# Last expert group over four banks, other tile groups, and keys evicted by one DVE addition

## The edit

- The first expert layer takes tiles in groups of 3, 3 and 2 (13, 13 and 11 blocks; before 15 and 15), the second in groups of 5 and 3 (12 and 10 blocks; before 11 and 11).
- Each lane's list of stages is given as one path of front and back halves (`PATHS`, the same order of tiles as before).
- In the last group (`tail`) the sorted rows of blocks 0 to 3 are made by products of the normalised tiles with 0/1 matrices, which DVE makes by comparing slot numbers with 0 to 511. Blocks 4 to 9 still come by scatter and fetch, four transposes to a bank. Buffers of the lanes, idle by then, hold rows, hidden values and two more weight slots (`WTAIL` is 5), and blocks rotate over four banks. The gather of the second bias and its addition to X are moved ahead of the blocks.
- Before a softmax or causal linear attention the four key evictions with bias on ACT are one DVE addition of 128x512.
- The strings of order are written anew.

```diff
-GROUPS3 = ((0, 1, 2, 3), (4, 5, 6, 7))
-GROUPS6 = ((0, 1, 2, 3), (4, 5, 6, 7))
-BLOCKS_MAX = 15
-PART = 5
-PARTS = 3
+GROUPS3 = ((0, 1, 2), (3, 4, 5), (6, 7))
+GROUPS6 = ((0, 1, 2, 3, 4), (5, 6, 7))
+BLOCKS_MAX = 18
+CUTS = (0, 2, 7)
 YRING = 4
 GRING = 4
 WRING = 3
+WTAIL = 5
+TAIL_BANKS = (6, 7, 0, 2)
+PART_BANKS = (4, 5, 1, 3)
+DIRECT = ((0, 2), (2, 4))
+FETCHED = ((4, 8), (8, 12))
 LANES = 3
...
+        tail = F6["groups"][-1]
+        flat = [lane["p"].rearrange("p i g q -> p (i g q)") for lane in lanes]
+        tail_xT = flat[0][:, 0:12 * 128]
+        tail_h = [hidden[:, 0].rearrange("p a b -> p (a b)")[:, 0:HID6], hidden[:, 1].rearrange("p a b -> p (a b)")[:, 0:HID6],
+                  flat[0][:, 1536:1536 + HID6], flat[1][:, 1028:1028 + HID6]]
+        tail_w = [w_ring[:, 0], w_ring[:, 1], w_ring[:, 2], flat[1][:, 0:2 * HID6 + C6], flat[2][:, 0:2 * HID6 + C6]]
+        place = [lanes[j % 3]["hi_v"][:, 512 * (j // 3):512 * (j // 3) + 512] for j in range(tail["n"])]
+        tail_parts = [*DIRECT, *((a, min(b, tail["nb"])) for a, b in FETCHED)]
+
+        def weight_slot(g, b):
+
+
+            m = g["m"] + b
+            if g is not tail:
+                return w_ring[:, m % WRING], w_in[m % WRING], m // WRING + 1
+            i = b % WTAIL
+            return tail_w[i], w_in[i], b // WTAIL + 1 + (len(range(i, g["m"], WRING)) if i < WRING else 0)
+
...
+                ahead = WTAIL if g is tail else WRING
+                for b in range(ahead):
                     weights(f, g, b)
...
+            if g is tail:
+
+                for j, t in enumerate(g["tiles"]):
+                    gather = g["gather"] + j
+                    e.wait_ge(F3["acc_ready"], gather - GRING + 1)
+                    e.indirect_dma_start(y_in[:, gather % GRING, 1, :], None, ins["b2"],
+                                         bass.IndirectOffsetOnAxis(ap=g["expert"][:, j:j + 1], axis=0)
+                                         ).then_inc(y_gathered[gather % GRING], 16)
+                    yield
...
+            e.wait_ge(*at(s, "k_out"))
+            e.tensor_tensor(s["qk"][:, NG:2 * NG, :], PS[:, b0, :].rearrange("p (g q) -> p g q", g=NG),
+                            s["w"]["bqk"][:, NG:2 * NG].unsqueeze(2).to_broadcast([128, NG, T]), ALU.add).then_inc(up(s, "k_ready"), 1)
+            yield
...
+            if g is tail:
+
+
+                e.wait_ge(iota_ready, 1)
+                for a, b in DIRECT:
+                    cols = slice(128 * a, 128 * b)
+                    for j in range(n):
+                        e.tensor_scalar(place[j][:, cols], iota512[:, cols], g["slot_f"][:, 0, j:j + 1], None,
+                                        ALU.is_equal).then_inc(placed, 1)
+                    yield
+                for j, t in enumerate(g["tiles"]):
+                    ring = (g["gather"] + j) % GRING
+                    e.wait_ge(y_gathered[ring], 16 * (gathers_before(g["gather"] + j) + 1))
+                    e.tensor_tensor(X[:, t, :], y_in[:, ring, 1, :], X[:, t, :], ALU.add).then_inc(f["stage_added"], 1)
+                yield
...
-            for out_key, ready, a, bank in (("q_out", "q_ready", 0, b1), ("k_out", "k_ready", NG, b0)):
-                e.wait_ge(*at(s, out_key))
-                for g in range(NG):
-                    last = e.activation(s["qk"][:, a + g, :], PS[:, bank, g * T:(g + 1) * T], ACT.Identity,
-                                        bias=s["w"]["bqk"][:, a + g:a + g + 1])
-                last.then_inc(up(s, ready), 1)
-                yield
+            e.wait_ge(*at(s, "q_out"))
+            for g in range(NG):
+                last = e.activation(s["qk"][:, g, :], PS[:, b1, g * T:(g + 1) * T], ACT.Identity,
+                                    bias=s["w"]["bqk"][:, g:g + 1])
+            last.then_inc(up(s, "q_ready"), 1)
+            yield
...
+        def act_tail(e, f, g):
+
+
+            def part(i):
+                a, b = tail_parts[i]
+                e.wait_ge(part_out, i + 1)
+                e.activation(tail_xT[:, 128 * a:128 * b], PS[:, PART_BANKS[i], 0:128 * (b - a)], ACT.Copy).then_inc(part_ready, 1)
+
+            part(0)
+            yield
+            part(1)
+            yield
+            for b in range(g["nb"] + 2):
+                m = g["m"] + b
+                if b in (4, 8):
+                    part(b // 4 + 1)
+                    yield
+                if b < g["nb"] and m % 2 == 0:
+                    yield from act_relu(e, f, m, TAIL_BANKS[b % 4], tail_h[b % 4], *weight_slot(g, b))
+                if b >= 2:
+                    yield from act_y(e, f, m - 2, TAIL_BANKS[(b - 2) % 4])
+
...
+                if g is tail:
+                    e.wait_ge(part_ready, 1 + next(i for i, (_, end) in enumerate(tail_parts) if b < end))
+                    e.wait_ge(f["y_ready"], g["m"] + max(b - 3, 0))
+                    bank, rows = TAIL_BANKS[b % 4], tail_xT[:, 128 * b:128 * b + 128]
+                else:
+                    e.wait_ge(f["xb_ready"], m + 1)
+                    bank, rows = bank_of(m), xbT[:, m % 2, :]
                 for at in range(0, HID6, 128):
-                    last = e.matmul(PS[:, bank_of(m), at:at + T], w[:, at:at + 128], xbT[:, m % 2, :], start=True, stop=True)
+                    last = e.matmul(PS[:, bank, at:at + T], w[:, at:at + 128], rows, start=True, stop=True)
...
+            def direct(i):
+
+
+                a, b = tail_parts[i]
+                e.wait_ge(placed, g["n"] * (i + 1))
+                for j, t in enumerate(g["tiles"]):
+                    last = e.matmul(PS[:, PART_BANKS[i], 0:128 * (b - a)], xn_all[:, t, :], place[j][:, 128 * a:128 * b],
+                                    start=(j == 0), stop=(j == g["n"] - 1))
+                last.then_inc(part_out, 1)
+
+            def fetched(i):
+
+                a, b = tail_parts[i]
+                k = i - len(DIRECT)
+                e.wait_ge(rows_in[k], 16 * len([q for _, q in groups if len(parts_of(q)) > k]))
+                for c in range(a, b):
+                    last = e.transpose(PS[:, PART_BANKS[i], 128 * (c - a):128 * (c - a + 1)], xb_in[:, c, :], ident)
+                last.then_inc(part_out, 1)
+
+            if g is tail:
+                direct(0)
+                yield
+                direct(1)
+                yield
+                for b in range(g["nb"] + 2):
+                    if b in (4, 8):
+                        fetched(b // 4 + 1)
+                        yield
+                    if b < g["nb"]:
+                        up(b)
+                        yield
+                    if b >= 2:
+                        down(b - 2)
+                        yield
+                return
```

More of the change, by code:

```diff
@@ new lines @@
+        "2232020300332202212020010200003000031110130303322013031212211030301121033130101012301122322011300302"
+        "0223021103032233200221031013120332123131122002233111201010130332331133323333313231312130030103223033"
+        "0303232000020200203013201210112321022300222220223222100203131211031131213131020030113012001201330330"
+        "0003003100000203010320022232101300220213223210320300001330001331000103212333112323313233132133313013"
+        "0232323333321033033011202212301011101132011213120203111300020303021103012230330120002023220300202000"
@@ L66 @@
+        "0023321112223200030123212313000132100013310001001032021233322222222020233030030110002201112120200211"
+        "0101233300101323231233103101033133312002200202003003003010101212200100112201123120000102110011302210"
+        "0021222022322222222301011122222200020123221211121112311111223322231132331012133133133333333333333333"
+        "333333313230333"
     ),
     "act": (
-        "0010221201000002201120200101201120212201221021010102212001002022010010002201221200211112012202201022"
-        "1001200111031000021300330133333330313033131331033333333311311331313333313113331133133331122020020102"
@@ L84 @@
-GROUPS3 = ((0, 1, 2, 3), (4, 5, 6, 7))
-GROUPS6 = ((0, 1, 2, 3), (4, 5, 6, 7))
-BLOCKS_MAX = 15
-PART = 5
-PARTS = 3
+        "0020102112210010212012020102010201001202121111021220200010011100121012020102120120110120202102130201"
+        "2210120100210211220320213313030231330312033033333023023231203003131031313303131303233230313203213303"
+        "2021021011022101003201221122101020012201202022122123010331233220323303033130303130302130303100020323"
+        "0133203033100130233023030312301332303032302102102120112021103101212201101211200012221030332113030003"
@@ L89 @@
+        "0202320323003130312331300321302302323023033003132313203032310230130320201021021201202120200110202111"
+        "0003011200202100221011011001021102202303322012332303303233021130230320312332313023202312133013233203"
+        "130323133231332312121210211212113333333333333231333333333333"
+    ),
+}
+GROUPS3 = ((0, 1, 2), (3, 4, 5), (6, 7))
+GROUPS6 = ((0, 1, 2, 3, 4), (5, 6, 7))
+BLOCKS_MAX = 18
+CUTS = (0, 2, 7)
 YRING = 4
@@ L91 @@
 WRING = 3
+WTAIL = 5
[3 more added lines that the diff above has]
```

(109 more changed lines are left out.)

48 lines of the change are left out of this document (18 added, 30 removed).

## The program it belongs to

```python
x = x + L0_attn(ln(x))            # causal softmax attention, 16 heads of 8, LoRA weights
x = x + L0_xattn(ln(x), ctx, ctx) # causal linear attention, elu features
x = x + L0_ffn(ln(x))             # 8 experts, top 2, hidden 256: (silu(x g) * (x u)) down
x = x + L1_attn(ln(x))            # linear attention, 16 heads of 64 (kernel: "wide")
x = x + L1_xattn(ln(x), ctx, mask)# softmax attention with a mask, 16 heads of 8 ("cross")

def L1_ffn(x):                    # 8 experts, top 1, hidden 512
    top_idx = argmax(x @ gate_w.T + gate_b + expert_bias)
    for e in range(8):
        h = relu(x @ w1[e] + b1[e])
        out += (top_idx == e) * (h @ w2[e] + b2[e])
x = x + L1_ffn(ln(x))
```

## Baseline

| | value |
|---|---|
| median of three runs | 632.4 us (628.13 to 633.19) |
| profiled execution, its own time | 629.7 us |
| span of that execution | 627.9 us |
| mean granted TensorE clock | 0.864 |
| PE busy | 489.2 us (78%) |
| DVE busy | 365.4 us (58%) |
| ACT busy | 232.7 us (37%) |
| POOL busy | 125.3 us (20%) |

### One profiled run, no edit

The page is one execution under the profiler, slowest core; times in us unless marked ns, Lnnn a source line. Parts: engine busy times, 40 slices in busy tenths (PEclk is TensorE's granted clock), DMA queues, the critical chain, the costliest instruction groups (busy, mean ns, idle before and its releaser), DMA issues.

```text
span 627.9 us, 10650 instructions
## 1 busy us (share of the span) xinstructions
PE 489.2 (78%) x3904; PEld 375.4 (60%) x3904; DVE 365.4 (58%) x1065; ACT 232.7 (37%) x662; POOL 125.3 (20%) x235
## 2 busy tenths in 40 slices
PE   3897689887778888599989988698979999515660
PEld 1655566656547766456767666566748797314550
DVE  2665685675866555689756665787673766221111
ACT  1325422334244335144535344355254553301220
POOL 5100211102420100345201011701221020520004
PEclk9969866777787789799989999899698999757995
DMA  9900000000005234100133331100051332133441
GB/s 298 367 20 3 1 1 2 1 1 1 27 21 156 95 114 120 28 17 27 48 104 112 112 98 46 31 1 2 1 162 40 103 94 81 46 127 93 148 122 50
DMA packets 32884, 45.81 MB, mean 73 GB/s; under 512 B 3232, under 2 KB 24352, under 8 KB 32704
## 3 DMA queue, kind: packets, MB, share of 16 engines
q1 hardware_dynamic: 31040, 41.46, 21.4%
q0 software_dynamic: 1792, 3.67, 2.1%
HBM read 36.21 MB, written 8.91 MB: 72 GB/s over the span
## 4 chain that ended last, share of the span: by engine, by line
PE 49%; DVE 19%; DMA 11%; ACT 7%; issue 6%; POOL 6%; SPq 2%; POOLq 0%; DVEq 0%; ACTq 0%
PE PS L1169 4%; PE PS L1040 4%; PE PS L1243 4%; DMA w_ring<-in_w_dram 4%; PE PS L1199 3%; PE PS L1110 3%; PE PS L1044 3%; PE PS L1066 3%; DMA xb_in<-f_xs 2%; PE PS L1085 2%; DVE lane_qks L521 2%; PE PS L1061 2%; PE PS L1240 2%; DVE lane_xn L513 2%; PE PS L1280 2%
## 5 line engine op out<-in xcount | busy, mean ns | idle before, releaser
L426 POOL TENSOR_TENSOR lane_ve<-lane_mv,lane_eps 128x1 f32<-128x1 f32 x48 | 10.9, 227 | 341.9 <-DVE lane_mv L509 341.9
L907 ACT ACTIVATE lane_qk<-PS,in_w 128x128 f32<-128x128 f32 x192 | 54.7, 377 | 31.6 <-PE PS L1040 25.6
L546 DVE TENSOR_REDUCE lane_mx<-PS 128x4 f32<-128x512 f32 x64 | 41.8, 684 | 23.9 <-PE PS L1066 23.6
L1243 PE MATMUL PS<-in_w,lane_xT 128*128 128x512 f32 x96 | 48.2, 609 | 3.2 <-DVE lane_p L805 3.1
L466 POOL DMA_INDIRECT y_in<-f_ys,f_slot x24 | 23.2, 967 | 115.5 <-DMA f_ys<-y_out_sb 110.0
L914 ACT ACTIVATE lane_p<-PS 128x512 f32<-128x512 f32 x64 | 35.6, 600 | 27.6 <-PE PS L1085 27.5
L770 DVE TENSOR_SCALAR hidden<-PS,w_ring 128x128 f32<-128x128 f32 x44 | 12.3, 354 | 48.9 <-PE PS L1199 48.9
L1169 PE MATMUL PS<-xbT,w_ring 128*128 128x128 f32 x240 | 36.2, 297 | 4.2 <-ACT xbT L938 2.2
L1157 PE MATMUL PS<-in_consts,xb_in 128*128 128x128 f32 x52 | 16.3, 314 | 25.8 <-DMA xb_in<-f_xs 20.1
L521 DVE SCALAR_TENSOR_TENSOR lane_qks<-lane_hi_v,in_consts,lane_qk 128x512 fp32r<-128x512 f32 x48 | 35.8, 746 | 0.8
L1110 PE MATMUL PS<-lane_p,lane_v 128*32 128x128 f32 x768 | 35.0, 340 | 1.5 <-ACT lane_p L914 1.4
(11 more groups left out here) (171 smaller groups left out, 1137.3 us busy)
## 6 DMA issues: line engine op xcount, KB each, us to landing
w_ring<-in_w_dram SPq DMA_DIRECT2D x30, 384.0 KB, 3.1
w_ring<-in_w_dram SPq DMA_DIRECT2D x22, 514.0 KB, 3.6
f_ys<-y_out_sb SPq DMA_DIRECT2D x52, 64.0 KB, 1.5
xb_in<-f_xs SPq DMA_DIRECT2D x10, 320.0 KB, 6.2
in_w<-in_w_dram SPq DMA_DIRECT2D x1, 3072.0 KB, 13.5
f_xs<-xb_in SPq DMA_DIRECT2D x2, 960.0 KB, 9.2
in_w<-in_w_dram SPq DMA_DIRECT2D x2, 772.0 KB, 10.3
f_xs<-xb_in SPq DMA_DIRECT2D x2, 704.0 KB, 7.2
```

The lines of the kernel that those rows point to most:

```text
L546: e.tensor_reduce(s["mx"][:, i, :], PS[:, (b1, b0)[i % 2], :].rearrange("p (g k) -> p g k", g=NG), AX.X, ALU.max).then_inc(up(s, "max_read ...
L907: last = e.activation(s["qk"][:, a + g, :], PS[:, bank, g * T:(g + 1) * T], ACT.Identity, bias=s["w"]["bqk"][:, a + g:a + g + 1])
L1243: last = e.matmul(PS[:, bank, :], s["xT"], w[:, u % 2 * HALF4:(u % 2 + 1) * HALF4], start=True, stop=True)
```

## Expected

TensorE was taken to bound the kernel up to about 540 us, then one chain in the last group to set the end. Terms: 632.4 + 7 - 7 - 14 - 7 = 611 us, range 599 to 625.

## Timing with the edit

The kernel now needs 6.5% less time.

The changed kernel took 588.9 us (586.5 to 592.6, four runs), beside 630.3 us for the kernel before, measured beside it: a ratio of 0.935, 95% interval 0.927 to 0.943. The profiled execution took 590.4 us, with a span of 588.5 us.

The account below looks back on a forecast made before the run.

Parts of the forecast that it names:

- a term with the wrong sign: Middle, ahead of the last group: the change adds work, net about 7 us more.
- The last group: End of the kernel: 7 us less for placing rows, 14 us less for the blocks, 7 us less for the last stretch.
- Placing rows by products in place of scatter and fetch: Start of the last group: about 4 us instead of 12, counted as 7 us less because the low clock slows first products.
- Ten blocks with five weight buffers and four banks in place of eleven with three and two: Blocks of the last group: 41 us become 27, bounded by TensorE still starting at the low clock, 14 us less.
- Three gathers behind the last block in place of eight: Last stretch: 17 us become about 10 with three gathers and biases fetched early, 7 us less.
- The middle: Up to about 540 us: TensorE nearly always busy; extra blocks cost about 15 us, 8 us credited back, net 7 us more.
- seven more blocks: First expert layer in the middle: 37 blocks, not 30, at 1.9 us plus a 0.3 us transpose each, about 15 us more.
- The keys: Middle: keys leave PSUM in one DVE addition instead of four ACT operations of 376 ns, sharing the 8 us credit.
- the 8 us credited: Middle: gain from shorter key evictions and each round of tiles releasing its own experts; TensorE hides most such latency.
- The rival: Middle: extra blocks and 24 key additions collide with attention lanes, 35 us; weights pace last group, 640 us; slower over 1%: 0.05.

## Looking back

### Why the prediction was right in direction and wrong in size

The forecast was 611 us (599 to 625); the kernel took 588.9 us beside 630.3 before. Two changes made it faster. The new way of doing the last expert group took 20.0 us off the stretch behind the last gate when it was put alone into the kernel before (609.3 us in all, ratio 0.969). New tile groups with their orders, alone, made the kernel some 22 us faster (602.8 us, ratio 0.965): 9 us by a last group of three tiles in place of four, and some 13 us ahead of it. In the whole change two thirds of the gain are where the forecast had them, in the last group; the rest came from a term with the wrong sign.

**The last group: right.** The forecast took 28 us off it; it lost 25.5 us (78.2 to 52.7 us from the last gate's rows to the end).
- Placing rows by products in place of scatter and fetch: forecast 7 us; the first up product came 5.9 us after the first scatter's issue and not 13.1, 7.2 us less.
- Ten blocks with five weight buffers and four banks in place of eleven with three and two: forecast 41 to 27 us; from the first up product to the last down product it went from 41.3 to 29.4 us. Two things kept it above: the first activation waited until 554.1 us for bias rows gathered ahead of it on DVE's path, though its products were done by 550.2 us, and weight transfers of 3.67 and 5.00 us still stood in the chain of waits:

```profile
561.40 3.67 DMA w_ring<-in_w_dram
...
568.56 5.00 DMA lane_p<-in_w_dram
```

- Three gathers behind the last block in place of eight: forecast 17 to 10 us, measured 17.4 to 11.0.
- With the new last group alone on the old tile groups, 20.0 us came off; with the old last group on the new tile groups, 9.1 us. The forecast had not told apart that three tiles shorten the group whatever its mechanism.

The Trainium skill, page "DMA: Bandwidth & Descriptors", section "Anatomy of one DMA — SWDGE (gpsimd) path", fits a transfer issued from GpSimd as about 2.0 us plus bytes over 436 GB/s, of which the first part does not scale with size. By that an estimate for 514 KB is 3.2 us. The transfers of weights here are issued from SyncE, so this is a comparison with another path: the trace has a median of 3.6 us for the 18 into the ring, near the estimate, and of 5.5 us for the four into the new buffers, well above it.

**The middle: wrong, and this is the step that failed.** The forecast said that TensorE is nearly always busy up to 540 us, that seven more blocks cost 15 us there and that new groups and shorter key evictions give back 8, a loss of 7 us net. Ahead of the last group the kernel became 13.9 us shorter, so 21 us were missed. The cost of the blocks was about right: their products and transposes took 13.2 us more of TensorE (9.3 and 2.3 us, and 1.6 for a twelfth block of the second expert layer, which the forecast left out), though its whole busy time rose by 2 to 8 us only. What failed is the step that TensorE bounds the middle and hides the waits. It was idle for 92.1 us there, and that fell to between 70.2 and 76.3, by 16 to 22 us and not by 8. The forecast read a mean busy share of 83%, 457.6 of 549.7 us, as saturation.

**The main cause of what was missed** is the new tile groups together with their orders, as the kernel with nothing else changed shows: 602.8 us at a ratio of 0.965 (0.957 to 0.973), some 22 us faster than before. Of those 9 us are the shorter last group; the others came off the middle in spite of seven more blocks.

How they did it is read from the traces. With groups of four no lane could begin the back half before the first expert group had given back four tiles: lane 2 stood empty from 195 to 266 us and lane 0 from 220 to 270, and the only filling was one attention lane and the experts' own chain. The same wait came again at the second group, with lane 0 empty from 355 to 401 us and lane 1 from 378 to 406. With groups of three the first expert results reached X at 209 us and not at 262, and between their tiles the lanes stood empty for 92 us in all and not for 257. TensorE was idle for 15.2 and 10.4 us in the two stretches in which lanes waited so, enough room for most of the fall, but no run shows how much of it came from there. A part of the fall is only that added work filled idle time: doing seven blocks' products twice cost the changed kernel some 6 us and not 14.5.

**The keys: a term too large.** One DVE addition of 690 ns stands in place of four ACT operations of 372 ns each. It had a share in the 8 us credited. With the four ACT operations put back the kernel took 587.7 us at a ratio of 0.940 (0.933 to 0.947), which is not clear of the change at 0.935; with the last group as before, putting them back turned 0.972 into 0.965. The Trainium skill, page "Trainium Architecture — The Big Picture", section "The five engines, in one table", has VectorE up to about three times faster per element than ScalarE in simple arithmetic. The trace agrees in kind: 1.49 us against 0.69 us is 2.2 times. Why it gave nothing measurable is not shown; ACT had 7% of the chain that ended last before and 4% in the changed kernel, so there was little to win.

**The rival** had the extra blocks and key additions collide with the lanes for 35 us. Doing seven blocks' products twice cost the kernel before 14.5 us (10 to 19) by the medians, part of it by a lower clock ahead of the doubled work, and the changed kernel some 6 us; nothing like 35. The rival's own terms do not add up to its 640 us either: 632.4 + 35 - 7 - 7, and 5 less for ten blocks at 3.6 us in place of 41, is 648.

**Open.** The groups and the order strings were changed together, and no run separates them. The traces bear on it: the first group's last gate came at 115 us and not at 149, 34 us earlier, and its first block began 31 us behind that and not 46. The first difference fits a group of three tiles in place of four, and the second may be the order. Nor is it shown why TensorE's whole busy time rose by less than the blocks' own. Nor was a kernel tried in which the biases are added behind the first activations.

### What to carry to other kernels

Before calling a stage bound by its busiest engine, ask at each barrier between stages which streams stand empty there, and for how long; 92 us of idle time spread over 550 us hid two barriers, each with two of three streams waiting. More padding work in smaller groups can pay where it lets the next stage start earlier, since a part of that work falls in time in which the engine would have waited. And when a transfer is moved ahead to save time at the end, look at which in-order engine waits for it: here the first activation stood behind it until 554.1 us.

### What the runs showed of the hardware

Executions of one and the same kernel mostly differ with their clock: the kernel before took 621.5 us at a mean granted clock of 0.872 and 635.8 at 0.843, though one execution took 628.0 us at 0.830. The clock was low for long early on, in dense work. TensorE was busy for 33.6 of the 40 us from 80 to 120 us in the changed kernel, at a mean granted clock of 0.63, so much of that time was at the lower level, 1.2 GHz; from 244 to 307 us it was busy for 59.4 of 63 us at 1.00, all at 2.4 GHz:

```profile
80.00:120.00 40.00, 33.60 (x248) 26.01 (x254) 29.30 (x84) 9.01 (x25) 7.39 (x18) 0.63 0.00 1
244.00:307.00 63.00, 59.38 (x529) 49.80 (x530) 52.33 (x148) 28.79 (x86) 9.25 (x23) 1.00 0.28 89
```

The Trainium skill, page "TensorE: Matmul & The Clock Gate", section "What's actually happening", has two levels, the low one as the default that activity releases. The trace agrees on the levels and on the low one where TensorE is mostly idle (0.50 in the routing of the last group, from 535.8 to 542.1 us, with 1.36 of 6.3 us busy); the long low stretch from 80 to 120 us came under steady work.
